# Identity turns in TensorE's waits, and inverse norms from a logarithm and an exponential on ScalarE

**Profile.** How to read it: one execution, slowest core, us unless ns; L and a number is a source line. 1 busy time by engine, 2 the same in 40 slices (tenths; PEclk the granted TensorE clock), 3 DMA queues, 4 the chain that set the end, 5 groups by cost and what they waited for, 6 DMA issues and landing times.

```text
span 550.3 us, 9589 instructions
## 1 busy us (share of the span) xinstructions
PE 444.4 (81%) x3238; PEld 358.4 (65%) x3238; DVE 461.0 (84%) x1275; ACT 256.5 (47%) x501; POOL 289.1 (53%) x367
## 2 busy tenths in 40 slices
PE   5850159995989958898789967898799987998997
PEld 4740148884757748686666656687575666786886
DVE  5699986989999996989999995988999997789542
ACT  1551125563465525453565524535537542443463
POOL 2027866768208756668407655566702765778100
PEclk9995558999989988998999987989899997999999
DMA  7500000000000010000000000000000000000000
GB/s 218 157 0 0 1 1 2 1 2 1 0 1 1 1 40 0 2 1 2 1 0 2 0 21 1 1 1 1 2 1 1 2 0 21 1 2 1 2 11 10
DMA packets 8434, 7.06 MB, mean 13 GB/s; under 512 B 1593, under 2 KB 7618, under 8 KB 8258
## 3 DMA queue, kind: packets, MB, share of 16 engines
q1 hardware_dynamic: 8386, 6.46, 3.9%
HBM read 5.41 MB, written 1.05 MB: 12 GB/s over the span
## 4 chain that ended last, share of the span: by engine, by line
DVE 40%; PE 31%; POOL 16%; issue 9%; ACT 3%; DMA 0%; SPq 0%; DVEq 0%; POOLq 0%; ACTq 0%
DVE tpA L1272 5%; DVE GV L1272 5%; DVE xr L1420 5%; PE BC L590 4%; PE HB L493 4%; POOL vt L1602 4%; DVE BC L1283 3%; POOL rinv L1637 3%; POOL big L1599 3%; PE HB L550 3%; PE GV L612 3%; DVE mm L1320 2%; DVE GV L1283 2%; PE HB L600 2%; PE HB L480 2%
## 5 line engine op out<-in xcount | busy, mean ns | idle before, releaser
L590 PE MATMUL BC<-xnT,winT 128*128 128x128 f32 x512 | 80.6, 308 | 52.8 <-ACT pr L901 29.8
L590 PEld LDWEIGHTS BC<-xnT,winT 128*128 128x128 f32 x512 | 71.1, 216 | 59.9 <-issue 30.8
L1599 POOL TENSOR_TENSOR big<-mm 128x256 f32<-128x256 f32 x64 | 50.1, 783 | 80.6 <-DVE mm L1320 80.5
L1622 POOL TENSOR_SCALAR uT<-uT,skipT 128x512 f32<-128x512 f32 x8 | 17.0, 2138 | 85.1 <-DVE w L1405 53.4
L1602 POOL TENSOR_TENSOR vt<-mm 128x256 f32<-128x256 f32 x64 | 58.0, 906 | 0.0
L542 PE MATMUL HB<-xnT,w 128*128 128x512 f32 x108 | 53.4, 620 | 3.1 <-ACT sqs L986 1.9
L612 PE MATMUL GV<-big,vt 128*128 128x128 f32 x256 | 46.8, 311 | 10.7 <-POOL vt L1602 10.7
L923 ACT ACTIVATE big<-GV 128x256 f32<-128x256 f32 x60 | 23.1, 385 | 67.8 <-PE GV L615 66.4
L1318 DVE TENSOR_TENSOR mm<-BC,pr 128x512 f32<-128x512 f32 x64 | 44.2, 691 | 9.3 <-POOL vt L1602 3.9
L1611 POOL TENSOR_TENSOR mm<-ab,pr 128x256 f32<-128x256 f32 x48 | 41.3, 882 | 17.8 <-ACT pr L901 17.8
L612 PEld LDWEIGHTS GV<-big,vt 128*128 128x128 f32 x256 | 38.6, 216 | 16.1 <-POOL vt L1602 13.7
(11 more groups left out here) (215 smaller groups left out, 1166.4 us busy)
## 6 DMA issues: line engine op xcount, KB each, us to landing
xr<-in_x SPq DMA_DIRECT2D x4, 256.0 KB, 4.8
winT<-in_w_inT SPq DMA_DIRECT2D x1, 1024.0 KB, 6.2
w<-in_rw SPq DMA_DIRECT2D x1, 1024.0 KB
out<-xr SPq DMA_DIRECT2D x3, 256.0 KB, 2.4
taps<-in_dw_wT SPq DMA_DIRECT2D x1, 512.0 KB, 3.8
w<-in_sw SPq DMA_DIRECT2D x2, 128.0 KB
out<-xr SPq DMA_DIRECT2D x2, 128.0 KB, 1.8
winT<-in_w_inT SPq DMA_DIRECT2D x1, 130.0 KB, 2.8
```

The lines of the kernel that those rows point to most:

```text
L590: last = pe.matmul(b[:, j * TS:(j + 1) * TS], winT[:, col:col + NS], xt, start=True, stop=True)
L1599: pool.tensor_tensor(wt[q % 8][:], m[:, 0], m[:, 3], ALU.add)
```

**Old kernel.**

| What | Number |
|---|---|
| Median of the runs | 553.29 us |
| The profiled execution | 552.04 us, span 550.3 us |
| TensorE's mean granted clock | 0.924 of full speed |
| Busy share of PE / DVE / ACT / POOL | 81% / 84% / 47% / 53% |
| Chain that ended last, by engine | DVE 40%, PE 31%, POOL 16%, issue 9%, ACT 3% |
| Chain, `rinv` on POOL (L1637) | 3% of the span |
| Granted clock in slices 4, 5 and 6 of 40 (41 to 83 us) | 0.5, 0.5, 0.5 |
| PE waiting for `ub` of POOL before `tail` (L648) | 5.1 us in 12 waits, the longest 1.0 us |

**Task.**

```python
def _l2norm(t):
    return t / jnp.sqrt(jnp.sum(t * t, axis=-1, keepdims=True) + EPS)
...
bc = bc.reshape(B, L, N_HEADS, 2, 2 * D_STATE)
Bm = _l2norm(bc[..., 0, :])
Cm = _l2norm(bc[..., 1, :])
...
def step(carry, inp):
    y, v = carry
    ...
    v = (v - dt4 * A * y + dt4 * u_t * Bv_t) / denom
    y = y + dt4 * v + dt4 * u_t * By_t
    o = einsum('bhpn,bhn->bhp', y, Cy_t) + einsum('bhpn,bhn->bhp', v, Cv_t)
...
x = x + mixer(layernorm(x))
x = x + experts(layernorm(x))      # gelu, top 2 of 8 by a softmax router, plus the shared expert
```

**Patch.**

`keep_busy` now writes the bank of HB that the next use would take, and first waits for that bank. Calls of it are added in TensorE's program: five turns after each of the first group's steps 15 to 32, three after each of the fills of every group but the last of them, four after the first pair's scaling, five in the last tile's `tail`, seven ahead of its output product, five ahead of the second layer norm's transposes, and more at the start. GpSimd no longer computes the power; ScalarE, which only copied the sums (and added epsilon), now takes their logarithm and then the exponential of minus a half of it. The table that holds both functions is loaded after each group's first pair, and no longer in the eighth step of the pairs.

```diff
-WARM = (10, 1, 7)
+WARM = (22, 3, 15)
+IDLE_STEP, PER_STEP, PER_FILL, AT_FIRST_PAIR = 14, 5, 3, 4
+AT_TAIL, AT_OUT, AT_NORM = 5, 7, 5
...
             def norm_T(kind, g):
+                if kind == LN2 and whole(g):
+                    keep_busy(AT_NORM)
                 pe.wait_ge(ln_xn, ln_index(kind, g) + 1)
...
             def keep_busy(n):
 
+                free = uses[0]
+                if free >= 2:
+                    pe.wait_ge(h_free, free - 1)
                 for _ in range(n):
-                    pe.transpose(GV[1][:, G_COLS], ident[:], ident[:])
+                    pe.transpose(HB[free % 2][:, 0:TS], ident[:], ident[:])
+
+            def first_pairs(g):
+
+                if g == 0:
+                    for i in range(IDLE_STEP, DS):
+                        pe.wait_ge(step, 3 * (i + 1))
+                        keep_busy(PER_STEP)
+                for q in range(2):
+                    proj(KP * g + q)
+                for n in range(1, FILL_OPS):
+                    pe.wait_ge(fill, FILL_OPS * g + n)
+                    keep_busy(PER_FILL)
+                pe.wait_ge(vc_done, KP * g + 1)
+                keep_busy(AT_FIRST_PAIR)
...
                     last.then_inc(r_done, 1)
+                if tile % GT == GT - 1 and tile < END:
+                    keep_busy(AT_TAIL)
                 pe.wait_ge(gm_done, NH * (tile + 1))
...
                 g, c = divmod(tile, GT)
+                if c == GT - 1 and tile < END:
+                    keep_busy(AT_OUT)
                 pe.wait_ge(skip_done, g + 1)
...
-            for q in range(2):
-                proj(q)
+            first_pairs(0)
...
-                    for q in range(2):
-                        proj(KP * (g + 1) + q)
+                    first_pairs(g + 1)
...
                 if k == F_EXP:
-                    if g:
-                        act.preload_act_table_set("natural_log_exp_and_others")
...
             def norms_copy(tile):
                 hb = h_read("norms", tile)
+                act.activation(nsq[:], view(hb, 0, (TS, 2), (32, NH)), ACT.Ln, bias=eps_l2[:]).then_inc(h_free, 1)
                 if tile:
-
-                    act.wait_ge(inv_done, tile)
-                act.activation(nsq[:], view(hb, 0, (TS, 2), (32, NH)), ACT.Identity, bias=eps_l2[:]).then_inc(h_free, 1)
+                    act.wait_ge(ub_done, tile)
+                act.wait_ge(h_free, h_read_of("norms", tile))
+                act.activation(rinv[:], nsq[:], ACT.Exp, scale=-0.5).then_inc(inv_done, 1)
...
                         pair(KP * g + k)
-                        if KP * g + k == NT * NH - 1:
+                        if k == 0:
                             act.preload_act_table_set("natural_log_exp_and_others")
...
             def ubar(tile):
 
                 g, c = divmod(tile, GT)
-                pool.wait_ge(h_free, h_read_of("norms", tile))
-                pool.tensor_tensor(rinv[:].rearrange("p i h -> p (i h)"), nsq[:].rearrange("p i h -> p (i h)"),
-                                   mhalf[:], ALU.pow).then_inc(inv_done, 1)
                 pool.wait_ge(inv_done, tile + 1)
```

**Effect.** Change in run time: +0.65%.

The kernel after takes 554.01 us (median of 41 runs; 550.18 us for the kernel before, 40 runs): the ratio is 1.0065, with a 95% interval of 1.0045 to 1.0085. By the ratio it is 3.6 us slower; 14 us faster had been forecast, counted from the 553.29 us of the first two runs.

The account below looks back on a forecast made before the run. The prediction took GpSimd's in-order powers and TensorE's low clock at the groups' starts as the bounds; 12 + 3 - 1 = 14 us gained gave 539 us, with a range of 531 to 547 us.

Parts of the forecast that it names:

- 12 us for GpSimd's powers: Chain between pairs' sums and scaling: of about 18 us of powers, 8.5 us at three group ends plus 3.5 us return.
- 3 us for TensorE's clock: Where the four groups' pairs begin: half of about 6 us lost to a low clock returns.
- 1 us for turns in the way: TensorE: 1 us is lost where a turn still runs when the awaited event comes.
- a chain of GpSimd work alone: End of the first three groups: two powers each, 1.4 us gained for each of six, 8.5 us.
- Its own rival: Turns delay first pairs and group ends, TensorE and VectorE bind, powers return only 4 us: about 565 us; no separate chance.
- 0.9 us for each of four tiles: Last group: TensorE soon takes over, idle about 1.1 us a tile, so the powers' removal gains 3.5 us.
- ScalarE's cost: ScalarE's logarithm and one more activation: about 0.25 us more, mostly ready when GpSimd arrives, as ScalarE idles half the time.
- The moved table load: Behind each group's first pair, where VectorE is busy with that pair: counted as nothing.
- The prediction's warning: Part of the rival: turns delay the first pairs and group ends by some 2 us at each of eight places.
- the losses of a low clock at the four starts: Where groups' pairs begin: clock 0.67 in the mean, eight projections 1.71 us against 0.91 later, about 6 us together.

Follow-up runs that it names:

- all eight traces: One profiled execution each of the kernel before, the kernel after and the six follow-up kernels that add or remove parts of the change.
- with the pauses filled: Kernel after with more turns after the last fill, the first pair's scaling, and ahead of the fourth projection and second pair's causal matrix: 548.43 us, ratio 0.9995 to kernel before.

**Why the prediction was wrong.**

The prediction added 12 us for GpSimd's powers, 3 us for TensorE's clock and took off 1 us for turns in the way. The 12 us did not come, which is most of the miss of 17.6 us. That the kernel became 3.6 us slower, and did not stay where it was, is due to the turns: those at the group ends cost 3.4 us, those ahead of the pairs 3.4 us, and those at the start gave 3.4 us back.

**The powers were not on the path.** The prediction took eleven powers of 1.65 us on GpSimd, found among the longest pieces of the chain, for about 18 us, and counted 12 us of them as gain. This is the step that failed, and it is the main cause of the miss. With the inverse norms moved to ScalarE and nothing else changed, the kernel took 549.21 us against 549.66 (ratio 1.0018, 0.9986 to 1.0051). GpSimd's powers were slack: without them GpSimd waits for VectorE's products instead, 98.4 us for 80.5 with this part alone and 105.2 us in the whole change, which is 24.7 of the 26.4 us that the powers took. The warning was in the chain before. Behind the power at 122.70 us and the next sums (L1602) it has, in order of time with start and length in us:

```profile
126.45 1.13 POOL vt L1602
127.59 2.33 issue
...
129.95 0.73 POOL big L1599
```

In these 2.33 us of "issue" GpSimd has nothing to do; it waits for the product that VectorE ends at 129.87 us. VectorE's program had run from 118.14 us to that point with no pause over 0.11 us, beside the power, and was the path. Without the power the 2.33 us become 3.05 us, and from one group's last pair to the next group's first only 0.24 to 0.26 us go. The prediction took GpSimd's stretch for a chain of GpSimd work alone and did not look at VectorE's timeline, busy 18.40 of 20 us between 118 and 138 us. Its own rival, that TensorE and VectorE bind as soon as the power is gone, named the mechanism, and even the 4 us that the rival left to the powers are more than the runs show.

**In the last group the move cost time.** The prediction gave 0.9 us for each of four tiles, from TensorE's idle time of 2.2 us in 20. With the norms alone moved, the last group's 16 pairs took 45.94 us for 45.76. From the sixth pair's scaling to the last's they took 33.41 us for 32.86, and all eight traces agree: 33.41 to 33.42 us in the four kernels with the norms on ScalarE, 32.85 to 32.86 in the four with the powers. The difference of 0.55 us comes where, with the norms on ScalarE, GpSimd's next sums run beside three operations of VectorE that had run beside the power. One of the three (L1339 before, L1338 with the norms alone) and GpSimd's work beside it, before and with the norms alone:

```profile
471.55 1.67 POOL L1637 TENSOR_TENSOR rinv<-nsq,mhalf 128x8 f32<-128x8 f32 x1
472.74 0.68 DVE L1339 TENSOR_TENSOR x<-tr,zz 128x512 f32<-128x512 f32 x1
```

```profile
465.38 1.17 POOL L1598 TENSOR_TENSOR big<-mm 128x256 f32<-128x256 f32 x1
465.89 1.21 DVE L1338 TENSOR_TENSOR x<-tr,zz 128x512 f32<-128x512 f32 x1
```

The three took 0.84, 1.21 and 1.10 us for 0.68, 0.68 and 0.69. That the sums beside them are the cause is read from this coincidence; no run changed it alone.

**ScalarE's cost was right.** One more activation was put at about 0.25 us and measured 0.21 us. The moved table load cost nothing that shows: in the first group VectorE's first two scalings lie 3.19 us apart, 3.18 before.

**The turns at the group ends cost more than the 1 us that was counted.** Without them the kernel took 548.41 us, a ratio of 1.0003 for 1.0065: 3.4 us. At each of three ends five, seven and five turns stood on the chain with 0.70, 0.77 and 0.76 us, and the stretch was 1.1 to 1.3 us longer than without them. TensorE runs in order: the output product starts the moment the seven end, so its inputs were there, and behind that product the next group's convolution waits. The prediction's warning, turns that delay the group ends, named this.

**The turns for the clock moved its fall into the work.** The prediction put the losses of a low clock at the four starts at 6 us and halved them because the turns might not bridge every pause. They bridged the wrong ones. The turns between the steps, in the fills and behind the first pair, alone, made the kernel 3.4 us slower (553.61 us, ratio 1.0062, 1.0024 to 1.0100). They hold the clock at 1.00 through the wait ahead of the pairs, where TensorE does nothing for the path; behind them is a pause of 2.1 to 2.7 us, while GpSimd works out the crossings between tiles, and the clock falls in it or within 1.2 us behind it instead. In the second group it was low, before, from 200 to 204 us and again from 207 to 211 us; after, it is 0.53 in the mean from 204 to 211 us, over the projections and sums that VectorE waits for, and VectorE's sixth pair comes 17.19 us behind the first, for 15.97 before. In the last group the fall moved from 456 to 463 us to 464 to 468 us, and the same six pairs take 14.13 us for 12.90. The Trainium skill, "TensorE: Matmul & The Clock Gate", section "HAM oscillation — how this bites in real kernels", describes a like pattern, a wait before each burst of matmuls, there for a DMA, that makes every burst start at the low rate; the trace agrees for this wait for GpSimd, with 0.50 in it or right behind it at each of the four starts.

Turns in that pause as well kept the clock at 1.00 there and took the ratio from 1.0065 to 0.9995 (0.70%, 3.9 us). That undoes the harm of the other turns; it is not the gain over the kernel before that the prediction counted. From the first to the sixth pair, the four groups together, VectorE takes 56.49 us with the pauses filled, 62.12 before, and 58.92 and 58.81 in two kernels without turns inside the groups (the norms alone, and the start's turns alone). So a low clock at the starts costs 2.3 to 5.6 us in single traces, and the 6 us are at the upper end. But with the pauses filled the clock falls later in the second and third groups, where from the sixth pair on they take 41.06 and 40.89 us for 39.44 and 39.45 with the norms alone. What holding the clock at the starts gives the whole kernel is thus not shown: the ratio of 0.9995, less what the other parts cost and gave, leaves a gain of 1.3 us for it, an estimate that lies within the noise.

**The start's turns were left out of the sum.** They were the one part that gained: alone 546.63 us against 550.26, ratio 0.9938 (0.9892 to 0.9984), 3.4 us. The eight products for the step sizes (L464) took 1.88 us before, and 1.07 with these turns, alone or in the whole change; the broadcasts of the first group (L480) took 3.79 us before, 3.21 with these turns alone and 2.06 in the whole change.

**The sum.** Norms +1.0 us (-0.8 to +2.8), group ends +3.4, first pairs +3.4, start -3.4: +4.4 us, against 3.6 us measured. The parts overlap in the clock, and the turns without the norms cost more (1.0131, 1.0080 to 1.0182) than this sum has for them. Of the 0.76 us that the norms save at three group ends, 0.55 us goes again in the last group. Whether the norms gain more beside the turns was not settled.

**What to carry to other kernels.**

A piece on the chain is worth removing only as far as the next engine lets it: look at what stands right behind it, and where that is "issue" or a wait, read the timeline of the engine that ends it, here VectorE, over the same microseconds. Then look at what will run in the removed piece's place, and beside what. Filler work on an in-order engine pays only in a wait that is sure to be longer than the filler. And to hold a clock, fill the last pause ahead of the work on the path: here, holding it through earlier waits only moved the fall into that work.

**What the runs showed of the hardware that was not expected.**

Turns of the identity raise the clock by themselves. In the kernel after TensorE does nothing else from 53.45 us on, and the clock goes from 0.50 to 1.00:

```profile
54.00:56.00 2.00, 2.00 (x11) 2.00 (x10) 1.76 (x8) 0.76 (x2) 1.20 (x2) 0.50 0.00 0
56.00:58.00 2.00, 2.00 (x13) 2.00 (x12) 1.86 (x8) 0.00 (x0) 2.00 (x4) 0.57 0.00 0
58.00:60.00 2.00, 2.00 (x20) 1.82 (x17) 1.76 (x8) 0.78 (x2) 2.00 (x3) 1.00 0.00 0
```

The Trainium skill, "TensorE: Matmul & The Clock Gate", section "Part 4: PE-mode transpose", says that the full clock does not engage for transposes, which do not count as busy in the same way; for these float32 turns, which are transposes, the measurement says otherwise.

In the last group an operation of VectorE over 128x512 took 1.21 us beside a sum of GpSimd over 128x256, which itself took 1.17 us; beside the power over 128x8 the same operation took 0.68 us, and such a sum takes 0.73 us where neither is held up. All eight traces of this case agree on where the longer time stands and where not; that the sum beside it is the cause is read from the coincidence.

The column of the granted clock is not to be trusted in the first microseconds. In the kernel before it stands at 1.00 from the start, while ten turns take 2.39 us; in the kernel after fifteen take 1.83 us from 10.17 us on, half as long each.

One and the same program lands on separate times. Of 29 runs of the kernel before on one chip, seven took 545.29 to 545.56 us, five 546.75 to 547.06 and ten 549.66 to 549.96. Falls of the clock that one trace has and another lacks fit this in size: before, it fell at 357 to 361 us, with eight projections of 1.95 us, and the third group took 41.40 us from its sixth pair to its last; the second group, without such a fall, took 39.75 us. That such falls are the cause of the separate times is only argued. A single trace is thus worth 2 or 3 us in its total, while a stretch without a change of the clock, as the group ends, repeats within 0.13 us.
